# Graph network kernel: four spans in place of five, one joining pass of five K-tiles, 384-row chunks in the last span alone

### What is the reference?

```python
h = relu(layernorm(x))
x = x + segment_sum(edge_weight[:, None] * (h[dst] - h[src]), src)
h = relu(layernorm(x))
w = silu(silu(edge_attr_8 @ W1 + b1) @ W2 + b2) @ W3 + b3      # 4 x 8 x 8 weights of each edge
messages = tensor_product(h[src], edge_attr_4, w)
x = x + h_self(h) + segment_sum(messages, dst) / 4
```

### What was edited?

Four constants and the table of joins change; everything else follows from them.

```diff
-SKS = (4, 4, 3, 3, 3)
+SKS = (4, 4, 4, 3)
-CLEAR_Q = 66
+CLEAR_Q = 44
-SHARES = (0.426, 0.287, 0.139, 0.08)
+SHARES = (0.405, 0.265, 0.2)
...
-    joins = {2: (0, first_ch[1] // P), 3: (first_ch[1] // P, first_ch[2] // P), 4: (first_ch[2] // P, first_ch[3] // P)}
-    KJ = joins[2][1]
+    joins = {Q - 1: (0, first_ch[Q - 2] // P)}
+    KJ = joins[Q - 1][1]
     KD = joins[Q - 1][1]
```

### What did one profiled run look like?

One profiled execution on the slowest core, in us unless ns is written; L12 is line 12 of the kernel. 1 busy time (PEld: TensorE's weight loads), 2 busy tenths in 40 slices (PEclk: granted clock), 3 DMA queues, 4 the chain that ended last, 5 costly groups with the idle time before them and its releaser, 6 DMA issues. The chain is left out here.

```text
span 8692.0 us, 184818 instructions
## 1 busy us (share of the span) xinstructions
PE 6491.8 (75%) x46821; PEld 4537.6 (52%) x46821; DVE 5930.1 (68%) x21603; ACT 4891.6 (56%) x20777; POOL 6279.7 (72%) x6494
## 2 busy tenths in 40 slices
PE   4666666666667677777747888888888888888887
PEld 2333333334444444444435666666666666666666
DVE  6444444456666677777867777777777777777777
ACT  3666666666666655655524555555555555555555
POOL 4777777777777777767625777777777777777776
PEclk6666666667777777777758888888888888888888
DMA  4333333335555566676663222222222222222222
GB/s 166 106 108 100 102 107 105 102 104 145 139 140 139 144 162 172 164 196 163 150 131 69 44 44 44 41 44 44 44 44 44 41 44 44 44 44 44 43 42 47
DMA packets 1051620, 803.80 MB, mean 92 GB/s; under 512 B 639962, under 2 KB 949963, under 8 KB 1047927
## 3 DMA queue, kind: packets, MB, share of 16 engines
q1 hardware_dynamic: 619904, 519.44, 24.5%
q0 software_dynamic: 209152, 149.21, 8.9%
q10 hardware_dynamic: 222442, 133.68, 5.4%
HBM read 466.74 MB, written 337.03 MB: 92 GB/s over the span
## 5 line engine op out<-in xcount | busy, mean ns | idle before, releaser
L981 POOL DMA_INDIRECT binned<-load_b,where x3232 | 3175.5, 983 | 1138.3 <-issue 999.2
L1298 POOL DMA_INDIRECT hs<-h_tab,idx_sb x3232 | 3064.4, 948 | 1190.7 <-issue 929.4
L1342 PE MATMUL paths_ps<-w_sb,hid_sb 65*128 65x256 f32 x6472 | 1786.1, 424 | 616.2 <-DVE parts L1432 605.5
L1342 PEld LDWEIGHTS paths_ps<-w_sb,hid_sb 65*128 65x128 f32 x6472 | 1308.5, 209 | 1023.6 <-DVE parts L1432 826.9
L1352 PE MATMUL acc_ps<-parts,onehot 128*128 128x248 f32 x6464 | 1783.7, 428 | 57.9 <-DVE parts L1432 57.9
L1313 ACT ACTIVATE scaled<-hs,sh_sb 128x32 f32<-128x32 f32 x3232 | 773.6, 310 | 1817.3 <-DMA hs<-h_tab,idx_sb 1745.1
L1352 PEld LDWEIGHTS acc_ps<-parts,onehot 128*128 128x128 f32 x6464 | 1436.5, 223 | 302.8 <-DVE parts L1432 82.6
L677 PEld LDWEIGHTS rank_ps<-in_bin,ones_b 128*128 128x128 bf16 x2424 | 234.2, 114 | 1714.7 <-DVE in_bin L914 1232.5
L1415 DVE TENSOR_TENSOR prod<-paths_ps,scaled 128x256 f32<-128x256 f32 x2424 | 877.8, 417 | 322.9 <-ACT scaled L1313 322.9
L677 PE MATMUL rank_ps<-in_bin,ones_b 128*128 128x294 bf16 (+2 forms) x2424 | 442.6, 305 | 841.7 <-DVE in_bin L914 841.4
L1320 ACT ACTIVATE dist<-iota_row,delta 128x128 f32<-128x128 f32 x3232 | 1020.0, 386 | 0.0
(11 more groups left out here) (192 smaller groups left out, 9108.5 us busy)
## 6 DMA issues: line engine op xcount, KB each, us to landing
hid_sb<-hidden SPq DMA_DIRECT2D x406, 256.0 KB
dig_sb<-digits SPq DMA_DIRECT2D x202, 512.0 KB
hidden<-hid ACTq DMA_DIRECT2D x202, 512.0 KB
feed<-binned SPq DMA_DIRECT2D x56, 1200.0 KB
binned<-load_b,where POOLq DMA_INDIRECT x3232
hs<-h_tab,idx_sb POOLq DMA_INDIRECT x3232, 2.4
feed<-binned SPq DMA_DIRECT2D x58, 800.0 KB
binned<-zeros SPq DMA_DIRECT2D x43, 800.0 KB
```

Of the source, the lines that this page charges most:

```text
L981: pool.indirect_dma_start(binned, bass.IndirectOffsetOnAxis(ap=where[:, c, t:t + 1], axis=0), load_b[:, c, t, :], None).then_inc(sent[c], 16)
L1298: pool.indirect_dma_start(hs[:, s, t, :], None, h2_tab, bass.IndirectOffsetOnAxis(ap=idx_sb[:, s, t:t + 1], axis=0)).then_inc(got[c], 16)
L1342: last = nc.tensor.matmul(paths_ps[:, c % 2, t, :], hid_sb[:, s, e:e + P], w3_sb[:], start=True, stop=True)
```

### How fast was the old version?

| | us |
|---|---|
| median of three runs | 8712.76 |
| lowest, highest | 8705.35, 8719.15 |
| profiled execution, its own time | 8693.85 |
| its span | 8692.0 |
| TensorE busy in the span | 6491.8 (75%) |
| GpSimd busy in the span | 6279.7 (72%) |
| VectorE busy in the span | 5930.1 (68%) |
| ScalarE busy in the span | 4891.6 (56%) |

### What happened to the run time?

New time over old: 0.9973, so close to no change.

| | before | after |
|---|---|---|
| median us (10 runs each) | 8704.14 | 8682.31 |
| lowest, highest | 8690.97, 8719.15 | 8673.88, 8690.0 |
| span of the profiled execution | 8692.0 | 8671.9 |

The ratio is 0.9973 (95% interval 0.9963 to 0.9982), so the kernel is about 0.3% faster; the two medians differ by 21.8 us. The forecast was 8695 us, 17 us under the median of three runs (8712.76 us) that it started from.

A forecast was written before the change was run, and what follows sets the result against it. GpSimd's issue of indirect DMAs was taken to pace the first layer's loop. Loop -68, fold blocks +43, combining +10 and smaller savings -2 sum to -17 us, so 8695 us, range 8670 to 8722 us.

The forecast's parts named there:

- Gain and loss: First layer's loop gains about 68 us; the fold stage behind it adds 43 us.
- The loop is paced by GpSimd's indirect DMAs: First layer's loop: 1.279 us an issue with 64 one-hot tiles an iteration, 41 us for 32 issues, so that folding is hidden.
- heavier clearing: First layer's loop: heavier clearing in the 47 iterations of 64 tiles may give back 7 us.
- The 96-tile iterations and the joins lose time: First layer's loop from 3100 us on: 118 us lost against the hidden pace before, 43 us after.
- A 96-tile iteration without joins: First layer's loop: such an iteration cost 42.2 us, 1.3 us over the hidden pace.
- The fold stage pays for 13 more blocks: Fold stage: nothing hides it; 13 more blocks at 3.3 us each add 43 us.
- the read of the feed sets the pace: Fold stage: a block takes 3.3 us with VectorE busy only 2.5 us, so the feed's read sets it.
- Combining a fifth K-tile: Combining after the fold blocks: a fifth K-tile beside four adds about 10 us.
- The preparation: The smaller clear tile and fewer membership steps save perhaps 2 us.
- The second layer stays: Second layer: no change in its time.

### Why was the prediction right, and where a term was not?

The main cause of the outcome: the first layer's loop became 65 us shorter, and the fold stage behind it gave 44 us of that back. The loop gained because only 16 of 48 joining steps are left in iterations that fold 96 one-hot tiles, and nowhere four to an iteration (some 37 us), and because no chunks of 384 rows are folded in it any more (some 28 us). Gain and loss were forecast (68 and 43 us), and so was the result, 17 us faster against a measured 22. That the two figures lie so close is in part luck: two terms were mis-sized by 16 us in all, and scatter hid most of it.

- **The loop is paced by GpSimd's indirect DMAs wherever 64 one-hot tiles or fewer are folded in an iteration.** Forecast as hidden; held. The iterations of 64 tiles run at 1.285 us for each indirect DMA, against 1.279 before. The 7 us allowed for heavier clearing are not shown: the same stretch of the five-span code took 1.279, 1.283 and 1.288 us in three kernels that do not differ there.
- **The 96-tile iterations and the joins lose time.** Forecast: 118 us lost against that pace before, 43 after. Measured: 117 and 41, and 34 and 48 in two more profiles of the same loop. The forecast left open which of the two does it, and the runs show that most of it takes both. On another chip, where the kernel before took 8669.67 us, it took 8615.2 without any joins, and with a quarter to a third of the tiles left out and all joins kept 8604.02. In the four-span kernel a pass of three K-tiles beside 64 tiles cost nothing.
- **A 96-tile iteration without joins was put at 1.3 us over that pace, whatever its chunks.** The runs show two prices. With joins left out, iterations that fold 24 chunks of four tiles lost 0.4 to 0.5 us each (6 us in 14, 7 us in 13), and those that fold 32 chunks of three tiles 2.2 us each (33 us in 15). Between the five-span and the four-span kernel, both without joins, the loop still differs by 28 us, and nearly all of it lies in these iterations; the changed kernel folds no chunk of 384 rows in its loop. What in such an iteration costs the time stays open, since no run changed the chunk size alone. So of the 65 us some 28 come from the iterations with three-tile chunks, and some 37 from the joins: 16 steps in place of 48 meet dense iterations, and nowhere four in one; the split is good to about 10 us. The forecast had no term for the chunk size. It took the 118 us as a whole, so its sum contains it all the same.
- **The fold stage pays for 13 more blocks, 43 us.** Measured 44; between further profiles of either fold stage it is 39 to 42 us. But the reason given, that the read of the feed sets the pace of 3.3 us, was true only of the wait, not of the DMA engines' rate: with five feed tiles in place of three the 48 blocks took 123.7 us instead of 153.0, at a DMA share of 0.97 instead of 0.77. The pace was that of three reads in flight. The Trainium skill ("DMA: Bandwidth & Descriptors", "Rules for kernel authors") advises issuing a DMA early and waiting late so that its fixed cost overlaps with compute; by those two numbers this stage agrees.
- **Combining a fifth K-tile, 10 us.** This term was too large: 2.6 us. The 22 further matmuls did add 7.5 us to TensorE's busy time in that stretch (40.8 to 48.4), but TensorE had waited there 9.7 us for VectorE's normalised rows, and this wait fell to 4.7. Adding busy time to an engine that spends part of the stage waiting for another was the mistake.
- **The preparation, 2 us saved.** This term was too small: 10.5 us. About 4 come from a shorter chain of counts (the index of the first clear is made at 58.9 instead of 63.1 us, with four spans to count instead of five and six histogram pieces instead of seven). Most of the rest was not seen at all: the table of sums no longer has spare rows, since 1280 chunks are ten full K-tiles, and its two zero writes (1.9 MB) fall away. With them put back the loop began at 146.1 us, where it begins at 138.5 to 140.7 without. The Trainium skill ("DMA: Bandwidth & Descriptors", "Issuing engines are not separate DMA queues") has DMAs of all issuing engines share the same 16 DMA engines; the trace agrees: with ScalarE's two writes under way, SyncE's writes behind them kept the stage closed for 21.9 instead of 15.6 us.
- **The second layer stays.** It took 7.1 us more in the profile. No instruction of it changed, and six further profiles, all with the same second layer, show gather stretches of 4046.6 to 4059.7 us, so this is scatter between executions. The two mis-sized terms made 16 us in the change's favour; this scatter and the 1.7 us at the end, with the loop 3 us short of its term and the fold blocks 1 us over theirs, took 13 of them back.

### What carries over to other kernels?

When side work is hung on a loop that one engine paces, read its cost per iteration at each density, not its total: here 64 one-hot tiles, with or without a joining pass beside them, were free, 96 tiles in chunks of four cost half a microsecond an iteration, and 96 tiles in chunks of three with four joining steps 8.6 us (97 issues in 150 us). Put all such work where there is slack, and count what the exposed stage behind the loop then has to do, for it is paid there in full. Where a change alters two things at once, here the number of dense iterations and the size of their chunks, look at a run that separates them before naming the one that gained. Look also for what the new sizes make superfluous, such as padding rows that need no clearing once a table fills whole tiles.

### What did the runs show of the hardware?

- An indirect DMA of 128 rows keeps GpSimd busy 0.96 us (median) and 0.3 us pass before the next, so 32 of them pace an iteration at 41 us as long as the messages are ready in time, as they were with 64 tiles an iteration (1.279 to 1.288 us an issue).
- In the fold stage, reads of 375 KB beside stores of 82.5 KB followed one another every 3.2 us at a DMA share of 0.77 with three tiles, and every 2.6 us at 0.97 with five. The sequence read, build, sum was bound by latency at a share that looks high; from issue to landing a read took 5.4 us (median) with three tiles and 7.9 with five.
- 1.9 MB of zero writes on ScalarE's queue delayed the stage boundary by 5 to 8 us: nothing in the next stage reads them, but in the code the stage ends only when they have landed.
